# New slots for the backward softmax operations in the first graph layer of a four-layer GNN kernel

### What does this kernel compute?

```python
eh = edge_attr_64 @ W_fcr.T
m = segment_max(eh, dst)
ex = exp(eh - m[dst])
alpha = ex / segment_sum(ex, dst)[dst]
agg = segment_sum(alpha * (h[src] + eh), dst)
```

### What was edited?

The slots of the backward operations are set anew on all engines. On VectorE and ScalarE the operations of a slot stand ahead of that slot's cast rather than behind it. `bwd_mul(st)` moves from slot 3 to 2, `bwd_mul(st + 1)` from 5 to 6, `bwd_features(st + 1)` from 3 to 4. The three batches of transposes of a step, issued together before, are spread one per slot over slots 4, 5, 6 and, for the odd step, slots 1, 2, 3 of the next tile; ScalarE's copies out and its stores follow them. The loads of the maxima move to slots 0 and 4. Beside this `list_get` goes from before scatter group 16 to before group 8, and the 8 `list_add` from groups 27 to 34 to groups 16 to 23. No instruction is added or removed.

```diff
@@ -287,7 +287,7 @@
         ROWS = {0: 1, 1: 1 + NBAT, 2: 1 + 2 * NBAT, 4: 1 + 3 * NBAT}
         NTH = {0: 0, 1: 1, 2: 2, 4: 3}
         SIDE = {0: 0, 1: 0, 2: 0, 4: 1}
-        GET_AT, ADD_AT = 16, 27
+        GET_AT, ADD_AT = 8, 16
         LIST_DVE, LIST_PE, LIST_OUT = (5, 0), (5, 2), (5, 5)
 
         def listed(p):
@@ -724,12 +724,6 @@
             for t in range(T):
                 st = (t - FWD_T) * 2
                 for c in range(NC):
-                    conv_at(dve, cast, 1, 0, t, c)
-                    if c == 0 and t and t % 2 == 0:
-                        for k in (t - 2, t - 1):
-                            sums_out(0, k, has[:, k:k + 1])
-                    if c == 0 and tail_at(t) is not None:
-                        tail0(tail_at(t))
                     if t < FWD_T:
                         if c in FWD_AT:
                             fwd(t * FWD_N + FWD_AT.index(c))
@@ -740,14 +734,19 @@
                         bwd_sub(st)
                     elif c == 2:
                         bwd_scan(st + 1)
-                    elif c == 3:
                         bwd_mul(st)
                     elif c == 4:
                         bwd_sub(st + 1)
-                    elif c == 5:
+                    elif c == 6:
+                        if st + 2 < STEPS:
+                            bwd_scan(st + 2)
                         bwd_mul(st + 1)
-                    elif c == 6 and st + 2 < STEPS:
-                        bwd_scan(st + 2)
+                    if c == 1 and t and t % 2 == 0:
+                        for k in (t - 2, t - 1):
+                            sums_out(0, k, has[:, k:k + 1])
+                    if c == 3 and tail_at(t) is not None:
+                        tail0(tail_at(t))
+                    conv_at(dve, cast, 1, 0, t, c)
             for k in (T - 2, T - 1):
                 sums_out(0, k, has[:, k:k + 1])
             tail0(NBAT - 1)
@@ -1180,14 +1179,15 @@
                             bwd_edges(k)
                         bwd_maxima(2)
                     if n > FWD_T:
-                        if c == 0 and 2 < st + 2 < STEPS:
-                            bwd_maxima(st + 2)
-                        if c == 2 and st + 2 < STEPS:
+                        if c == 0 and st >= 2:
+                            bwd_maxima(st + 1)
+                        if c == 4:
+                            if st >= 2:
+                                bwd_maxima(st + 2)
                             bwd_edges(st + 2)
-                        if c == 4 and st + 3 < STEPS:
+                        if c == 6:
                             bwd_edges(st + 3)
-                        if c == 5 and st + 3 < STEPS:
-                            bwd_maxima(st + 3)
+            bwd_maxima(STEPS - 1)
             load_ext(0, NBAT - 1)
 
             for h in range(2):
@@ -1341,19 +1341,34 @@
                 act.wait_ge(b_sub, st + 1)
                 S.activation(b_pm[st % 3], b_pm[st % 3], ACT.Exp).then_inc(b_ex, 1)
 
-            def turned_out(st):
+            def turned_out(st, j):
+                h = st % 2
+                if j == 0 and st >= 2:
+                    act.wait_ge(b_st[h], 32 * (st // 2))
+                act.wait_ge(b_full, st * NB + j + 1)
+                S.activation(exo[h][:, :, 4 * j:4 * j + 4, :],
+                             flip[(st * NB + j) % 2].rearrange("p (m a c) -> p a m c", m=4, a=2),
+                             ACT.Copy).then_inc(b_free, 1)
+
+            def turned_store(st):
                 h, b = st % 2, STEPS - 1 - st
-                if st >= 2:
-                    act.wait_ge(b_st[h], 32 * (st // 2))
-                for j in range(NB):
-                    act.wait_ge(b_full, st * NB + j + 1)
-                    S.activation(exo[h][:, :, 4 * j:4 * j + 4, :],
-                                 flip[(st * NB + j) % 2].rearrange("p (m a c) -> p a m c", m=4, a=2),
-                                 ACT.Copy).then_inc(b_free, 1)
                 act.wait_ge(b_free, (st + 1) * NB)
                 for a in range(2):
                     act.dma_start(ex_d[a, b * SB:(b + 1) * SB, :].rearrange("(p k) c -> p (k c)", k=BL),
                                   exo[h][:, a, :, :].rearrange("p m c -> p (m c)")).then_inc(b_st[h], 16)
+
+            def turned_before(st, c):
+                if c == 0:
+                    turned_out(st - 2, 2)
+                    turned_store(st - 2)
+                if c == 1:
+                    turned_out(st - 1, 0)
+                    turned_out(st - 1, 1)
+                if c == 2:
+                    turned_out(st - 1, 2)
+                if c == 4:
+                    turned_store(st - 1)
+
             act.wait_ge(s_prep, marks["tab", 0])
             act.dma_start(trow.rearrange("(t p) c -> p t c", p=P), tab[0][:, 0:T, :]).then_inc(s_row, 16)
             for st in range(4):
@@ -1362,8 +1377,7 @@
             for t in range(T):
                 st = (t - FWD_T) * 2
                 for c in range(NC):
-                    conv_at(act, copied, 0, 0, t, c)
-                    if c == 0 and tail_at(t) is not None:
+                    if c == 3 and tail_at(t) is not None:
                         root()
                     if c == 0 and tail_at(t - 1) is not None:
                         act.wait_ge(s_prep, marks["tab", 1, tail_at(t - 1)])
@@ -1371,22 +1385,33 @@
                     if t < FWD_T:
                         if c in FWD_AT:
                             fwd(t * FWD_N + FWD_AT.index(c))
+                        conv_at(act, copied, 0, 0, t, c)
                         continue
                     if st == 0 and c == 0:
                         act.dma_start(carry[0:F, :], f_pm[1][F:P, SB - 1:SB]).then_inc(s_carry, 16)
                         act.dma_start(carry[F:P, :], f_pm[1][0:F, SB - 1:SB]).then_inc(s_carry, 16)
                         maxima(0)
                     if c == 1:
+                        if st:
+                            turned_out(st - 1, 0)
                         exps(st)
+                        if st:
+                            turned_out(st - 1, 1)
+                    elif st:
+                        turned_before(st, c)
+                    if c == 0:
                         maxima(st + 1)
                     if c == 4:
-                        turned_out(st)
+                        turned_out(st, 0)
+                        if st + 2 < STEPS:
+                            maxima(st + 2)
                     if c == 5:
                         exps(st + 1)
-                    if c == 5 and st + 2 < STEPS:
-                        maxima(st + 2)
                     if c == 6:
-                        turned_out(st + 1)
+                        turned_out(st, 1)
+                    conv_at(act, copied, 0, 0, t, c)
+            for c in (0, 1, 2, 4):
+                turned_before(STEPS, c)
             root()
             act.wait_ge(s_prep, marks["tab", 1, NBAT - 1])
             keep_rows(tab[1], NBAT - 1)
@@ -1566,17 +1591,17 @@
                 pe.wait_ge(b_scan, st + 1)
                 features(st % 2, b_ea[st % 2]).then_inc(b_mm, 1)
 
-            def bwd_turns(st):
-                pe.wait_ge(b_xe, st + 1)
-                for j in range(NB):
-                    w = st * NB + j
-                    if w >= 2:
-                        pe.wait_ge(b_free, w - 1)
-                    for n in range(2):
-                        cols = slice(2 * j + n, SB, BL)
-                        TP(flip[w % 2][:, n * 2 * P:n * 2 * P + P], b_pm[st % 3][:, cols], ident[:, :])
-                        mm = TP(flip[w % 2][:, n * 2 * P + P:(n + 1) * 2 * P], xe[:, cols], ident[:, :])
-                    mm.then_inc(b_full, 1)
+            def bwd_turn(st, j):
+                w = st * NB + j
+                if j == 0:
+                    pe.wait_ge(b_xe, st + 1)
+                if w >= 2:
+                    pe.wait_ge(b_free, w - 1)
+                for n in range(2):
+                    cols = slice(2 * j + n, SB, BL)
+                    TP(flip[w % 2][:, n * 2 * P:n * 2 * P + P], b_pm[st % 3][:, cols], ident[:, :])
+                    mm = TP(flip[w % 2][:, n * 2 * P + P:(n + 1) * 2 * P], xe[:, cols], ident[:, :])
+                mm.then_inc(b_full, 1)
 
             def chunk(p, t, c, width, table):
 
@@ -1619,17 +1644,20 @@
                     if t < FWD_T:
                         if c in FWD_AT:
                             fwd(t * FWD_N + FWD_AT.index(c))
-                    elif c == 1:
-                        bwd_features(st)
-                    elif c == 3:
-                        bwd_features(st + 1)
-                    elif c == 4:
-                        if st == 0:
+                    elif c in (1, 2, 3):
+                        if c == 1:
+                            bwd_features(st)
+                        if st:
+                            bwd_turn(st - 1, c - 1)
+                    elif c in (4, 5, 6):
+                        if c == 4:
```

(8 more changed lines are left out.)

### What does the profiler show before the change?

One profiled execution on the slowest core, in us unless ns is written; L12 is line 12 of the kernel. 1 busy time (PEld: TensorE's weight loads), 2 busy tenths in 40 slices (PEclk: granted clock), 3 DMA queues, 4 the chain that ended last, 5 costly groups with the idle time before them and its releaser, 6 DMA issues.

```text
span 7402.4 us, 128428 instructions
## 1 busy us (share of the span) xinstructions
PE 5336.7 (72%) x47490; PEld 4830.5 (65%) x47491; DVE 4707.2 (64%) x6264; ACT 3748.0 (51%) x2900; POOL 3298.5 (45%) x3416
## 2 busy tenths in 40 slices
PE   0110687677777766799999999954778787877877
PEld 0110565555655655699999999954767777766766
DVE  8784566665665566678887888833555555555555
ACT  0111333455555555578787787710445454544555
POOL 0006777777777750000001000057767676666730
PEclk9555899888898899899999999977999999998998
DMA  9963899877777777666666666633666666666665
GB/s 353 373 231 50 250 310 310 245 207 214 216 219 210 213 216 221 203 186 193 197 195 176 203 196 190 200 79 81 145 143 147 142 147 143 145 136 137 148 128 112
DMA packets 1647803, 1407.91 MB, mean 190 GB/s; under 512 B 902034, under 2 KB 1511827, under 8 KB 1646751
## 3 DMA queue, kind: packets, MB, share of 16 engines
q1 hardware_dynamic: 840469, 987.40, 44.9%
q10 hardware_dynamic: 694608, 354.86, 18.5%
q0 software_dynamic: 112128, 57.61, 4.5%
HBM read 878.67 MB, written 363.28 MB: 168 GB/s over the span
## 4 chain that ended last, share of the span: by engine, by line
PE 45%; DVE 19%; ACT 11%; issue 10%; DMA 6%; POOL 6%; DVEq 1%; ACTq 1%; SPq 0%; POOLq 0%
PE pair L1594 24%; PE pair L1705 7%; PE wide L1729 6%; POOL cells L1043 3%; PE wide L1555 3%; ACT u L1481 3%; DVE u L425 3%; DMA pm_d<-u 3%; DVE u L426 3%; ACT batch L1481 3%; POOL u L1076 2%; DVE u L697 2%; PE flip L1577 2%; ACT u L1350 2%; ACT wide L1332 1%
## 5 line engine op out<-in xcount | busy, mean ns | idle before, releaser
L1322 ACT ACTIVATE u<-u 128x1792 bf16<-128x1792 uint8 x1278 | 2128.7, 1691 | 1302.1 <-PE pair L1594 701.1
L1594 PE MATMUL pair<-tab,u 128*128 128x192 bf16 (+1 forms) x28812 | 2591.1, 251 | 20.3 <-ACT u L1322 20.3
L1594 PEld LDWEIGHTS pair<-tab,u 128*128 128x128 bf16 x28812 | 2513.1, 100 | 98.8 <-ACT u L1322 22.3
L600 DVE TENSOR_REDUCE u<-u 128x1792 bf16<-128x1792 uint8 x878 | 1751.9, 2016 | 844.9 <-PE pair L1594 759.4
L1076 POOL DMA_INDIRECT u<-zrows,stage x1664 | 1597.4, 960 | 1438.5 <-DMA zrows<-batch 783.0
L1043 POOL DMA_INDIRECT cells<-val,idx x1664 | 1615.1, 971 | 1087.1 <-issue 1071.5
L1705 PE MATMUL pair<-u 128*128 x4880 | 937.6, 350 | 420.7 <-DVE u L854 399.1
L1705 PEld LDWEIGHTS pair<-u 128*128 128x128 f32 x4880 | 853.8, 203 | 498.0 <-issue 497.5
L1555 PE MATMUL wide<-u,wbd 128*128 128x512 f32 (+1 forms) x1120 | 483.0, 559 | 410.3 <-DVE u L697 295.9
L1481 ACT ACTIVATE u<-u 128x1792 bf16<-128x1792 uint8 x294 | 496.7, 1690 | 413.1 <-PE wide L1729 404.9
L1481 ACT ACTIVATE batch<-u 128x1792 bf16<-128x1792 uint8 x294 | 497.0, 1690 | 409.5 <-PE wide L1729 373.6
(11 more groups left out here) (247 smaller groups left out, 4384.5 us busy)
## 6 DMA issues: line engine op xcount, KB each, us to landing
u<-cells SPq DMA_DIRECT2D x2058, 224.0 KB, 3.1
cells<-zt SPq DMA_DIRECT2D x98, 1568.0 KB, 15.8
u<-in_ea SPq DMA_DIRECT2D x280, 384.0 KB
ex_d<-u ACTq DMA_DIRECT2D x280, 384.0 KB
u<-ex_d SPq DMA_DIRECT2D x208, 512.0 KB
pm_d<-u ACTq DMA_DIRECT2D x140, 384.0 KB
u<-pm_d SPq DMA_DIRECT2D x140, 384.0 KB, 3.6
u<-gate_d ACTq DMA_DIRECT2D x280, 96.0 KB
```

What stands on the lines that cost most here:

```text
L600: return V.tensor_reduce(to, of.unsqueeze(3), AX.X, ALU.max)
L1322: return S.activation(to, of, ACT.Copy)
L1594: mm = M(acc(t // 2 * 2 + b)[:, 0:width], ring[:, q % nr, (b * CK + k) * P:(b * CK + k + 1) * P], table[:, j, 0:width], start=j == 0 and b ...
```

### How fast was the old version?

| what | value |
|---|---|
| median of 3 runs | 7402.86 us |
| the profiled execution's own time | 7405.49 us |
| its span in the trace | 7402.4 us |
| TensorE busy | 5336.7 us (72%) |
| VectorE busy | 4707.2 us (64%) |
| ScalarE busy | 3748.0 us (51%) |
| GpSimd busy | 3298.5 us (45%) |

### What was predicted before the run?

It took the scatter as the backward part's next limit, capping the gain near 300 us. An earlier start of 75 us plus 70 tiles x 2.6 us gave 257, less tails 245: 7158 us, 7100 to 7265 in 8 cases of 10.

### Faster or slower?

New time over old: 1.0053, so slower.

The changed kernel takes 7443.16 us (median of 10 runs, 7433.95 to 7459.66) against 7404.03 us (10 runs, 7384.99 to 7425.73): a ratio of 1.0053, 95% interval 1.004 to 1.0066. It is slower by half a per cent.

The account below looks back on a forecast made before the run.

Parts of the forecast that it names:

- The list gather eight groups earlier gives 75 us: Start of the first layer: gathering list rows before scatter group 8 starts it up to 80 us sooner; 75 us counted.
- The forward tiles keep their length: First layer, forward part: the 28 tiles, with DMA engines at 0.92 to 0.98 busy, take as long as before.
- Putting the scan and the multiplication ahead of the casts takes most of 5.5 us a tile of TensorE's waits away: First layer, backward: TensorE's waits of 233 us for the scan and 100 us for the multiplication mostly go.
- ScalarE will wait for some of them, so I take 22 us a tile.: Backward part: maxima loads come close behind the transposes freeing their buffer; allowing for ScalarE's waits, 22 us against 24.6 a tile.
- the 19 to 20 of the slots alone: Backward part: 19 to 20 us a tile if only the new order of operations (the weave) set the pace.
- the scatter's 21.4: Backward part: 1664 scatter columns over 98 tiles, 17 columns or 21.4 us a tile, as the next limit.
- The scatter caps the gain at 300 us: Layer's end: scatter ends about 2734 us, last tiles not before about 2785, layer now near 3095; gain at most about 300.
- The way to the other side: Backward steps: late multiplication and late ScalarE casts lose 1 us a step, 140 us, giving about 7470 us; slower 0.03.

### Why was the prediction wrong?

The main cause of the slowdown: the new slots put the load of the maxima and ScalarE's copy of them so close together that ScalarE, in its program order, stood idle for nearly the whole load, 592.6 us of the 1300 us from 1400 to 2700, about 12 us of each 26.0 us tile. With the copy fed from a tile already on the chip, and the load still running without a reader, the changed kernel took 7150 us (one run) in place of 7443, and a backward tile 22.0 us in place of 26.0. Both ends had moved. In the program of the kernel before, the copy stands four slots (odd steps) or six (even steps) behind the cast that lets SyncE go on to the load; the new order sets the loads two or four slots later and ScalarE's copies one slot earlier, and the copy now stands in the very next slot.

The forecast was 7158 us, faster by 245. Its points:

- **The list gather eight groups earlier gives 75 us.** Right at the start of the layer, a little less at its end. The layer's first scan starts 74.6 us sooner, the backward part 66.6 us sooner. With the gather moved alone the kernel took 7332.6 us against 7398.2, a gain of 66 us.
- **The forward tiles keep their length.** Nearly: from the first forward scan to the first copy of maxima 585.0 us before and 593.0 after, so 8 us of the head start went there.
- **Putting the scan and the multiplication ahead of the casts takes most of 5.5 us a tile of TensorE's waits away.** Those waits did go (333.5 us in 1500 us fell to 14.8), but the step from there to a shorter tile failed: 440.7 us of waits for ScalarE's casts and copies out took their place, and TensorE does the work of a tile in no less time: 17.3 us busy a tile before (352.97 us of 500 at 24.5 us), 18.0 after (344.69 of 500 at 26.04). The 5.5 us were a little low, too: the 1500 us that were divided by 61 tiles began ahead of the backward part, and from 1400 to 2700 us the same two waits are 316.4 us in 53 tiles, 6.0 us each.
- **"ScalarE will wait for some of them, so I take 22 us a tile."** This is the step that failed. The prediction saw that the loads come close behind something and that ScalarE would wait, but allowed for this 2 to 3 us a tile over the 19 to 20 of the slots alone, and 0.6 over the scatter's 21.4. ScalarE waited about 12 us a tile, and the tile took 26.0. It also named the wrong releaser. The loads hardly waited for the transposes that free their buffer (5.4 us in 1300 us) but for their turn in SyncE's queue, behind a load of cells that waits for the very ScalarE cast that stands just ahead of the copy (SyncE waited 800.6 of 1300 us for ScalarE's casts, 233.7 before). That closes a ring: cast, then load, then copy, then the next cast. Widening the ring at either place gave time back: the load moved ahead of the cell load, 152 us; the copies moved behind a cast (odd steps) and an exponent (even steps), 127 us; both, 182 us (against the changed kernel's 7443 us, and uncertain by 6 to 8 us, since it was not measured again beside these).
- **The transfer itself.** The prediction has no term for it. The page before shows 3.6 us from issue to landing; in the changed kernel the median is 6.1 us, and two of them are the 12 us a tile. By the timeline the load now goes out in a burst with one to four loads of cells, one of edges and two of gates, where before SyncE mostly issued it alone.
- **The scatter caps the gain at 300 us.** Not reached. SyncE waited 16.0 us for it in 1500 us. Even with the copy fed from the tile on the chip the stage ran at 22.0 us a tile, not at the scatter's 21.4.
- **The way to the other side** was half right in kind and close in rate. It named two causes, the multiplication that waits for the third batch of transposes, and casts late behind copies and maxima that are late, at 1 us a step. The first did not occur (VectorE was idle ahead of the multiplication for a transpose once, for 3.1 us); the second did. It cost 0.77 us a step (13.02 against 12.25), 107 us over the stage. The stage begins 69 us sooner and ends 38 us later, and the span grew by 35. It had been given a chance of 0.03, with the ring not seen.

The new slots are not bad in themselves. With both moves of the load and the copy they take 7261 us, 71 us less than the kernel of before with the early gather alone.

### What carries over to other kernels?

When operations are moved in a program order, follow each load to its first reader and ask two things: how long is the distance from issue to use, and what stands ahead of the issue in its queue. If the issue waits behind a buffer that the reader's own engine frees just ahead of the reader, that engine has next to no work left to hide the transfer: here ScalarE was done 0.1 us after the issue and then stood for 7.29 us, while the DMA engines were less busy than before (0.64 against 0.72). A wait that a profile before does not show (7.7 us here) is no sign that there is none to come. What must be read is the slack of the transfer, the time between issue and the moment at which the reader could start: in the two steps shown it was 14 us before, for a transfer of 3.6, and 0.1 us after.

### What did the runs show of the hardware?

Two things were not expected. The same 384 KB load took 3.6 us from issue to landing before and 6.1 us after (medians), while the DMA engines' busy share over the stage was lower (0.64 against 0.72). What the timelines show to differ is that it is now issued in a burst with other loads; that this is the reason was not tested by itself. Its place within the burst mattered little: with the load issued ahead of the load of the cells the median was 6.2 us.

And a stall of TensorE can cost more than its own length. In the changed kernel, before an idle stretch and after it:

```profile
2504.40 1.34 PE L1619 MATMUL pair<-tab,u 128*128 128x193 bf16 x14
...
2524.34 0.50 PE L1602 MATMUL flip<-ident,u 128*128 128x128 f32 x1 [5.76 <-ACT u L1349]
...
2525.28 2.47 PE L1619 MATMUL pair<-tab,u 128*128 128x193 bf16 x14
```

The same 14 matmuls took 1.34 us with no such wait ahead of them and 2.47 us after 5.76 us of idleness. The granted clock was 1.00 from 2504 to 2506 us, the 2.4 GHz level, and 0.50 from 2524.3 to 2527.5, that of 1.2 GHz; from 2528 to 2530 it was 1.00 again. Over 1400 to 3000 us the mean granted clock was 0.83 after and 0.88 before. The Trainium skill, page "TensorE: Matmul & The Clock Gate", section "What's actually happening", has the same two levels, the lower one for an engine that has been idle; this trace agrees.
